# More staging places for queries, the last token tiles in freed memory, and another table of late weight casts

### Which function is being tuned?

```python
# x: (4, 4096, 1024) float32; 16 heads of 64; 8 experts, top 2, hidden size 2816
x = x + attention(layernorm(x), w_qkv, b_qkv, w_out, b_out)   # rope, causal softmax
h = layernorm(x)
probs = softmax(h @ router_w)                                 # router_w: (1024, 8)
w, idx = top_k(probs, 2); w = w / sum(w)
y = sum over the two chosen experts e of w_e * ((silu(h @ gate[e]) * (h @ up[e])) @ down[e])
x = x + y
```

### What was edited?

Turned queries get eight staging places, in the columns of the key buffer that the last chunk's transposed rows take later, in place of two tiles. The residual tiles 14 and 15 get their own memory: their input and sum lie in the attention output of chunk 1 and their normalised form in the buffer of probabilities. Their input is loaded once chunk 1 has been projected. The last four tiles take their statistics one by one, then share one computation of the scale, and are normalised after it. The input of tiles 2 to 13 is asked for 8 pairs of key tiles earlier, and two steps of the first two query chunks are followed by a longer gap. The casts are dealt out otherwise: 66 in the projections (70 before), 120 in attention (116 before), and the last 45 by a table of blocks.

```diff
-CAST1 = 70
+LATE = {1: 6, 2: 6, 3: 6, 6: 6, 7: 6, 10: 6, 11: 6, 14: 3}
+CAST1 = 66
 CAST3 = 186
...
-            qst = [EA(nc.sbuf_tensor(f"qst{i}", [128, 512], BF16)) for i in range(2)]
+            qst = [kT_sb[:, i, SQ:SQ + 512] for i in range(8)]
...
                 def take_lnT(n):
                     c, t = n // 4, n % 4
                     e.wait_ge(tr_done, n + 1)
+                    if n == 4 * (NCH - 1):
+                        for i in range(8):
+                            e.wait_ge(q_out[i], 64)
...
-                        m = 8 * c + ft
-                        if m >= 2:
-                            e.wait_ge(q_out[m % 2], 16 * (m // 2))
-                        e.activation(qst[m % 2][:, :], ropeP[r % 2][:, :], AF.Copy).then_inc(rope_ev, 1)
+                        if c > 0:
+                            e.wait_ge(q_out[ft], 16 * c)
+                        e.activation(qst[ft], ropeP[r % 2][:, :], AF.Copy).then_inc(rope_ev, 1)
                         e.wait_ge(rope_ev, r + 1)
-                        e.dma_start(qT_s[ft, :, c * 512:(c + 1) * 512], qst[m % 2][:, :]).then_inc(q_out[m % 2], 16)
+                        e.dma_start(qT_s[ft, :, c * 512:(c + 1) * 512], qst[ft]).then_inc(q_out[ft], 16)
...
-            xr = [xq[:, D:2 * D], EC(nc.sbuf_tensor("xr1", [128, D], F32))[:, :]]
-            hx = [EC(nc.sbuf_tensor(f"hx{i}", [128, D], BF16)) for i in range(2)]
+            xr = [xq[:, D:2 * D], EC(nc.sbuf_tensor("xr1", [128, D], F32))[:, :]] * 7
+            xr += [ao[1][:, 4 * i:4 * i + 4, :].rearrange("p a q -> p (a q)").bitcast(F32) for i in range(2)]
+            hx = [EC(nc.sbuf_tensor(f"hx{i}", [128, D], BF16))[:, :] for i in range(2)] * 7
+            hx += [p_sb[:, i, :, :].rearrange("p a q -> p (a q)") for i in range(2)]
...
                         STEP_AT[g] = (k, s)
-                        g += 2
+                        g += 6 if k < 2 and s in (6, 11) else 2
...
-                    if g - 18 in NORM2_AT and NORM2_AT[g - 18] + 2 < OT:
-                        load_x(e, NORM2_AT[g - 18] + 2)
+                    if g - 10 in NORM2_AT and NORM2_AT[g - 10] + 2 < 14:
+                        load_x(e, NORM2_AT[g - 10] + 2)
+                    if g in FREE_AT:
+                        e.wait_ge(t_mm, NSTEP * 2 + 14)
+                        load_x(e, 14)
+                        load_x(e, 15)
...
                 for i in range(4):
                     store_tile(e, 12 + i)
-                    if i < 2:
-                        load_x(e, 14 + i)
...
-                for s in range(4):
+                for s in range(8):
                     last_step(s)
                     if s % 2 == 1:
-                        norm2(12 + s // 2, NSTEP * 3 + s + 1)
-                for s in range(4, NSTEP - 1):
+                        measure(12 + s // 2, NSTEP * 3 + s + 1)
+                scale_of(0, 3, 15)
+                for i in range(4):
+                    norm2(12 + i)
+                for s in range(8, NSTEP - 1):
                     last_step(s)
-                    if s == 9:
-                        norm2(14, NSTEP * 3 + 6)
-                    if s == 12:
-                        norm2(15, NSTEP * 3 + 8)
...
-                        if s in ((0, 2, 4, 6, 8, 10) if b <= 4 else (2, 5, 8)) and n_cast < NP:
+                        if s % 2 == 0 and s // 2 < LATE.get(b, 0):
                             cast_pieces(e, n_cast, n_cast + 1)
                             n_cast += 1
```

More of the change, by code:

```diff
@@ L215, in build_program @@
             u_mm, u_done, rope_mm, rope_ev = sem("u_mm"), sem("u_done"), sem("rope_mm"), sem("rope_ev")
-            q_out = [sem("q_out0"), sem("q_out1")]
+            q_out = [sem(f"q_out{i}") for i in range(8)]
             NU = [24 if c < 4 else 16 for c in range(NCH)]
@@ L253, in sync1 @@
                 e.wait_ge(qz0, 3)
-                e.wait_ge(q_out[0], 256)
-                e.wait_ge(q_out[1], 256)
+                for i in range(8):
+                    e.wait_ge(q_out[i], 64)
                 for x in range(4):
@@ L463, in build_program @@
             onesf = v_sb[:, NT * VT:NT * VT + 128]
[L464 to L469, removed]
+            bst2 = EC(nc.sbuf_tensor("bst2", [128, 4, 12], F32))
+            mv2 = EC(nc.sbuf_tensor("mv2", [128, 4, 2], F32))
+            nvv2 = EC(nc.sbuf_tensor("nvv2", [128, 4], F32))
+            nhi2 = EC(nc.sbuf_tensor("nhi2", [128, 4], I32))
+            rstd2 = EC(nc.sbuf_tensor("rstd2", [128, 4], F32))
+            nuu2 = EC(nc.sbuf_tensor("nuu2", [128, 4], F32))
             top_v = EC(nc.sbuf_tensor("top_v", [128, 4, 8], F32))
@@ L492, in build_program @@
             av_ev, rc_done, bc_mm, ao_done = sem("av_ev"), sem("rc_done"), sem("bc_mm"), sem("ao_done")
-            xr_in = [sem("xr_in0"), sem("xr_in1")]
-            x2_out = [sem("x2_out0"), sem("x2_out1")]
-            h_out = [sem("h_out0"), sem("h_out1")]
+            xr_in = [sem(f"xr_in{i}") for i in range(4)]
+            x2_out = [sem(f"x2_out{i}") for i in range(4)]
+            h_out = [sem(f"h_out{i}") for i in range(4)]
             bo_in, bo_rdy = sem("bo_in"), sem("bo_rdy")
@@ L550, in build_program @@
             assert len(LOAD_AT) == NX - 4
+            FREE_AT = [max(g for g, (k, s) in STEP_AT.items() if k == 2 and s in P_AT) + 2]
             def first_col(j, kp):
@@ L558, in turned, with place_of @@
                 return NSTEP * k + ((10, 13, 16, 19)[i] if k == 3 else (6, 11, 16, 19)[i])
+            def place_of(q):
+                return q % 2 if q < 14 else q - 12
             def tile_of(q):
@@ L583, in sync3 @@
                     store_tile(e, 12 + i)
-                    if i < 2:
-                        load_x(e, 14 + i)
                 store_w(e, 3)
                 for i in range(2):
-                    e.wait_ge(x2_out[i], 128)
-                    e.wait_ge(h_out[i], 128)
+                    e.wait_ge(x2_out[i], 16 * 7)
+                    e.wait_ge(h_out[i], 16 * 7)
+                    e.wait_ge(x2_out[2 + i], 16)
+                    e.wait_ge(h_out[2 + i], 16)
                 e.wait_ge(wf_out, 64)
             def load_x(e, q):
-                if q >= 2:
+                if 2 <= q < 14:
                     e.wait_ge(x2_out[q % 2], 16 * (q // 2))
                 t = tile_of(q)
-                e.dma_start(xr[q % 2], xk_d[t * 128:(t + 1) * 128, :]).then_inc(xr_in[q % 2], 16)
+                e.dma_start(xr[q], xk_d[t * 128:(t + 1) * 128, :]).then_inc(xr_in[place_of(q)], 16)
             def store_tile(e, q):
@@ L600, in store_tile @@
                 e.wait_ge(ln2_rdy, q + 1)
-                e.dma_start(h_s[t * 128:(t + 1) * 128, 0:512], hx[q % 2][:, :].bitcast(F32)).then_inc(h_out[q % 2], 16)
-                e.dma_start(x2_s[t * 128:(t + 1) * 128, :], xr[q % 2]).then_inc(x2_out[q % 2], 16)
+                e.dma_start(h_s[t * 128:(t + 1) * 128, 0:512], hx[q].bitcast(F32)).then_inc(h_out[place_of(q)], 16)
+                e.dma_start(x2_s[t * 128:(t + 1) * 128, :], xr[q]).then_inc(x2_out[place_of(q)], 16)
             def store_w(e, k):
@@ L675, in turn_h @@
                         dt = 4 * half + i
-                        ins = e.transpose(psT3[:, i * 128:(i + 1) * 128], hx[q % 2][:, dt * 128:(dt + 1) * 128],
+                        ins = e.transpose(psT3[:, i * 128:(i + 1) * 128], hx[q][:, dt * 128:(dt + 1) * 128],
                                           idb_sb[:])
@@ L808, in residual, with measure @@
                     slot, oc = 4 * k + u // 2, u % 2
-                    x = xr[slot % 2]
+                    x = xr[slot]
                     if oc == 0:
-                        e.wait_ge(xr_in[slot % 2], 16 * (slot // 2 + 1))
+                        e.wait_ge(xr_in[place_of(slot)], 16 * (slot // 2 + 1) if slot < 14 else 16)
                     e.wait_ge(t_mm, n)
                     e.tensor_add(x[:, oc * 512:(oc + 1) * 512], bank, x[:, oc * 512:(oc + 1) * 512]).then_inc(t_free, 1)
-                def norm2(slot, n):
-                    x = xr[slot % 2]
+                def measure(slot, n):
+                    x = xr[slot]
@@ L817, in norm2 @@
                     e.wait_ge(t_free, n)
-                    e.wait_ge(v_own, own[0])
[L819 to L825, removed]
@@ L826, in norm2, with scale_of @@
-                    e.wait_ge(v_own, own[0])
-                    if slot >= 2:
+                    if slot < 13:
+                        e.wait_ge(v_own, own[0])
+                    e.bn_stats(bst2[:, slot % 4, 0:6], x[:, 0:512])
+                    e.bn_stats(bst2[:, slot % 4, 6:12], x[:, 512:1024]).then_inc(bn_done, 1)
+                def scale_of(a, b, slot):
+                    e.wait_ge(bn_done, slot + 1)
+                    if slot > b - a:
+                        e.wait_ge(ln2_rdy, slot - (b - a))
+                    for i in range(a, b + 1):
+                        ins = e.bn_aggr(mv2[:, i, :], bst2[:, i, :])
+                    ins.then_inc(v_own, 1)
```

(15 more changed lines are left out.)

### Where does the old version spend its time?

The page is one execution under the profiler, slowest core; times in us unless marked ns, Lnnn a source line. Parts: engine busy times, 40 slices in busy tenths (PEclk is TensorE's granted clock), DMA queues, the critical chain, the costliest instruction groups (busy, mean ns, idle before and its releaser), DMA issues.

```text
span 2709.4 us, 40434 instructions; the slowest of 8 cores (2639.2 to 2709.4 us)
## 1 busy us (share of the span) xinstructions
PE 2227.5 (82%) x11303; PEld 1010.9 (37%) x11303; DVE 1287.9 (48%) x2897; ACT 846.6 (31%) x1280; POOL 622.6 (23%) x745
## 2 busy tenths in 40 slices
PE   5777789888889878763298699898999989898990
PEld 2333334333333333221144244344444444444440
DVE  4643466577665666542543143243433434343435
ACT  1211122688779768450011011111111111111110
POOL 0000000000000000000043243333333333333325
PEclk9888899999999999886599799899999999999995
DMA  9999998799999999949189948717071354453038
GB/s 185 145 143 139 146 144 121 98 112 112 140 138 113 135 143 112 164 97 160 50 99 184 222 72 211 163 37 253 17 232 61 116 173 141 149 168 125 17 106 283
DMA packets 138979, 367.56 MB, mean 136 GB/s; under 512 B 62801, under 2 KB 71377, under 8 KB 126994
## 3 DMA queue, kind: packets, MB, share of 16 engines
q0 software_dynamic: 101584, 287.18, 60.5%
q1 hardware_dynamic: 32578, 73.60, 9.5%
q10 hardware_dynamic: 4608, 4.20, 0.5%
HBM read 1012.72 MB, written 156.57 MB: 432 GB/s over the span
## 4 chain that ended last, share of the span: by engine, by line
PE 34%; DMA 13%; issue 1%; DVE 1%; POOL 1%; ACT 0%; POOLq 0%; DVEq 0%; ACTq 0%; SPq 0%
PE guP L1109 22%; PE yP L1128 10%; DMA v_sb<-wtabs,wrow_i 7%; DMA wtabs<-wtab 5%; PE aTP L1118 1%; DMA kT_sb<-wtabs,wrow_i 1%; POOL v_sb L1074 1%; PE hTP L1094 0%; DMA v_sb<-ys,ypos_i 0%; DVE kT_sb L1282 0%; DVE gp_sb L1266 0%; DVE act_sb L1271 0%; ACT th_sb L1159 0%; DVE lo_1h L1224 0%; DMA xb<-hs,idt 0%
## 5 line engine op out<-in xcount | busy, mean ns | idle before, releaser
L753 ACT ACTIVATE p_sb<-sps 128x1024 bf16<-128x1024 f32 (+3 forms) x640 | 541.8, 894 | 201.2 <-PE sps L634 195.0
L1266 DVE SCALAR_TENSOR_TENSOR gp_sb<-th_sb,guP 128x256 bf16<-128x256 bf16 x429 | 180.8, 421 | 730.0 <-ACT th_sb L1159 730.0
L1159 ACT ACTIVATE th_sb<-guP 128x256 bf16<-128x256 f32 x429 | 164.6, 384 | 1084.7 <-PE guP L1109 1084.6
L1109 PE MATMUL guP<-kT_sb,hgT 128*128 128x512 bf16 x1872 | 450.3, 384 | 30.5 <-DMA kT_sb<-wtabs,wrow_i 28.7
L1109 PE MATMUL guP<-v_sb,hgT 128*128 128x512 bf16 x1560 | 378.7, 387 | 56.3 <-DMA v_sb<-wtabs,wrow_i 49.0
L634 PE MATMUL sps<-xq,kT_sb 128*128 128x512 bf16 (+3 forms) x1280 | 346.0, 352 | 39.1 <-ACT p_sb L753 35.0
L140 POOL DMA_DIRECT2D wtabs<-wtab x231 | 122.9, 532 | 1062.8 <-DMA wtabs<-wtab 1052.5
L649 PE MATMUL aops<-p_sb,v_sb 128*128 128x512 bf16 (+3 forms) x1280 | 344.8, 352 | 0.5 <-DVE p_sb L782 0.3
L1061 POOL DMA_INDIRECT kT_sb<-wtabs,wrow_i x228 | 226.3, 993 | 381.5 <-PE yP L1128 356.9
L1109 PEld LDWEIGHTS guP<-kT_sb,hgT 128*128 128x128 bf16 x1872 | 183.7, 99 | 259.4 <-issue 45.6
L1061 POOL DMA_INDIRECT v_sb<-wtabs,wrow_i x190 | 188.7, 993 | 311.2 <-PE yP L1128 294.4
(11 more groups left out here) (169 smaller groups left out, 1785.7 us busy)
## 6 DMA issues: line engine op xcount, KB each, us to landing
wtabs<-wtab POOLq DMA_DIRECT2D x231, 512.0 KB, 9.9
xq<-xk SPq DMA_DIRECT2D x32, 512.0 KB, 13.1
ys<-y_sb SPq DMA_DIRECT2D x39, 256.0 KB
kT_sb<-wtab POOLq DMA_DIRECT2D x6, 1536.0 KB, 18.2
kT_sb<-x2s SPq DMA_DIRECT2D x16, 512.0 KB, 10.2
out<-kT_sb SPq DMA_DIRECT2D x16, 512.0 KB, 6.9
v_sb<-wtab POOLq DMA_DIRECT2D x5, 1536.0 KB, 42.7
xb<-xk SPq DMA_DIRECT2D x8, 512.0 KB, 13.3
```

What stands on the lines that cost most here:

```text
L753: e.activation(p_sb[:, g % 4, :, c0:512], sps[g % 2][:, :].rearrange("p (a q) -> p a q", a=2)[:, :, c0:512], AF.Exp, scale=0.125).then_inc ...
L1109: ins = e.matmul(guP[n % 2][:, :], hgT[b % 2][:, dt, :], w_sl[s][:, dt * 512:(dt + 1) * 512], start=(dt == 0), stop=(dt == DT - 1))
L1159: e.activation(th_sb[:, :], guP[n % 2][:, 0:256], AF.Tanh, scale=0.5).then_inc(th_done, 1)
L1266: e.scalar_tensor_tensor(gp_sb[:, :], th_sb[:, :], 1.0, guP[n % 2][:, 0:256], ALU.add, ALU.mult).then_inc(gp_done, 1)
```

### How long did it take before?

| | us |
|---|---|
| time before, median of 3 runs | 2703.15 |
| lowest and highest run | 2686.51, 2895.76 |
| profiled execution, its own time | 2711.24 |
| its span on the slowest core (core 5) | 2709.4 |
| spans of the eight cores | 2639.2 to 2709.4 |
| TensorE busy (share of span) | 2227.5 (82%) |
| VectorE busy | 1287.9 (48%) |
| ScalarE busy | 846.6 (31%) |
| GpSimd busy | 622.6 (23%) |

### What was predicted before the run?

The prediction took each of three places to have its own bound, with TensorE idle in each and stages following one another, so 30 + 38 + 30 = 98 us came off 2703 us: 2605 us, range 2570 to 2655 us.

### Faster or slower?

New time over old: 0.9564, so faster.

The changed kernel took 2614.25 us (median of 4 runs, 2572.51 to 2828.92) against 2706.69 us of the kernel before (4 runs). The ratio is 0.9564, with a 95% interval of 0.9482 to 0.9645. That is 118 us less (2706.69 x 0.0436), and the kernel is faster by over 2%. The slowest core's span in the profiled execution fell from 2709.4 to 2589.1 us.

A forecast was written before the change was run, and what follows sets the result against it.

The forecast's parts named there:

- 30 us in the projections: Projections: eight staging tiles remove TensorE's 49.5 us of waits for turned query copies; 30 us of it taken as gain.
- 38 in the tail: End of attention: early-loaded input removes TensorE's 46.3 us wait behind tile 14; less 8 us, a gain of 38 us.
- 30 in the expert stage: Expert blocks: casts kept out of blocks 4, 5, 8 and 9 save 30 of the 52 us lost beside gathers.
- all three causes: Query copies awaiting staging tiles, tile 14's input awaiting stored memory, casts sharing queue and DMA engines with expert gathers.
- The forecast's 8 us for it: Tail: one scale chain for four tiles makes the first transposes later; 8 us taken back, estimated from 46.3 less 35.8.
- as was foreseen: Expert blocks: the new table's three casts in block 14 will meet some core's change of weights; no separate size given.
- The other side: Whole kernel: about 2720 us if projections gain nothing, six-cast groups cost 35 us each, and later first weights cancel the tail's saving.

### Why was the prediction right, and where it was off?

The forecast was 2605 us, 98 us less, made of 30 us in the projections, 38 in the tail and 30 in the expert stage. The kernel took 2614.25 us in the median and 118 us less by the ratio. The direction and all three causes were right. One cause was missed, the term of the projections was too small and that of the tail too large. That 2614.25 lies so near 2605 is in part luck: by the ratio the kernel takes 2703.15 x 0.9564 = 2585 us, and the forecast of 98 us falls 20 us short. Term by term the misses are +10.7, +26.0, -9.1 and -1.7 us, so they also cancel in part.

The main cause of the measured outcome is that TensorE stopped waiting for memory that had not yet been freed or filled, at four places, and each was put back alone on the chip. With two staging tiles for queries again the projections grew by 35.8 us. With the inputs of the residual tiles asked for late again attention grew by 33.1 us. With the old order of the last four tiles the tail grew by 27.5 us. With the late casts in their old blocks the expert stage grew by 20 us in the mean of six cores. Together that is 116 us, of the 118 that were measured; the other stretches grew by 1 us at most in each case. That the sums agree so well is in part chance, for the same stretch of unaltered code differs by 5 to 11 us between executions; what is shown is that each of the four costs about 20 us or more when it is put back.

- Projections, forecast 30 us, measured 40.7 us between the medians of the cores (489.8 to 449.1). The wait behind the two staging tiles, 49.5 us, vanished, and TensorE's higher granted clock (0.94 for 0.90 over the same 1,728 matmuls), for which the sum had no term, gave 17.5 us more, so TensorE was done 66 us sooner. The forecast took only 30 of the 49.5 us, because the DMA engines were full and part of the gain might come back as a later wait. It did: the wait for normalised rows hardly grew (56.0 to 59.6 us over the whole stage), but at the end TensorE stood 25 us at the barrier until the last casts had landed. With five casts fewer in the stage that wait was 1.6 us.
- Attention, forecast nothing, measured 26.0 us (733.2 to 707.2). This is the step that failed: the change asks for the residual inputs 8 pairs of key tiles sooner, and the sum had no term for it. It could be read in the profile of before: two waits of TensorE behind a residual sum, the longer one because the sum's input had not landed, 14.9 and 4.2 us on the slowest core and 22.6 us together in the median of all. They are 0.0 in the changed kernel and 28.3 us with the late asking. The early asking and the longer gaps between steps were put back together, so their shares stay open.
- Tail, forecast 38 us, measured 28.9 us (127.6 to 98.7). The wait of 46.3 us behind tile 14 vanished and the common normalisation cost 7.6 us. The forecast's 8 us for it came near, though it was said to be 46.3 less 35.8 us, which is 10.5. What was left out is that six loads of the first expert's weights, 9.4 MB as written, are issued when attention ends and keep the DMA engines full for some 65 us, as they did before. The shorter tail's last stores now fall among them: a barrier wait of 21.3 us, for 5.0 before. With those loads shrunk to 256 of 6,144 columns it fell to 5.0 us and the tail to 81.8 us. The early loading and the common normalisation were also put back together only.
- Experts, forecast 30 us, measured 28.3 us between medians, and 20 us where the old casts were put back. The first two changes of expert were freed (626 and 719 matmuls in their 160 us became 777 and 802), and the three casts that the new table puts into block 14 slowed the third, by about 10 us on core 5, as was foreseen.
- The other side, a time of 2720 us, asked that the projections gain nothing, that the moved casts cost 35 us at each change of expert, and that the tail's gain be lost to the later first weights. Only a part of the last came: 16 us of the tail, and not because the casts delayed the weights, for the last weight load landed 65.4 us after the end of attention, where it had landed 64.5 us after it before (medians of the cores).

### What carries over to other kernels?

A kernel whose stages end in barriers has one bound per stage; take the gain of each from the wait that ends last there, and read every wait that the diff touches, also a short single one far from the change's main part. When the waits of the compute engine are taken away in front of full DMA engines, ask what the barrier behind them will wait for: here parts of two gains came back as waits of 25 and 21 us, and moving five casts from one stage to the next moved most of the wait with them. Background transfers that share a queue and engines with gathers on the path belong in the blocks between the gathers, for every data-dependent place at which these can fall.

### What did the runs show of the hardware?

- Taking waits away from TensorE raised its granted clock over the same 1,728 matmuls from 0.90 to 0.94, a mean over its two levels of 2.4 GHz (1.0) and 1.2 GHz (0.5). Their busy time fell from 373.3 to 355.8 us, 17.5 us beside the 49.5 us of waits. With the waits put back it was 0.91 and 370.8 us.
- A barrier opened 10 us after GpSimd's last instruction before it, and 3.4 us after the last transfer of GpSimd's casts on every one of eight cores, though no instruction of the kernel waits for that cast there. With five casts fewer TensorE's wait at it fell from 25 to 1.6 us. That the barrier waits for outstanding DMAs of GpSimd is inferred from this; no run has such a barrier with the wait and the transfers taken apart.
- A 512 KB store from SyncE landed in 4.3 us when the weight loads were shrunk and in 23.5 us beside six of 1.5 MB each from GpSimd (core 5).
